# Exp sums moved first, w_proj multiplied with the gate row, and Silu for the last four tiles

**Trace summary.** How to read it: one execution, slowest core, us unless ns; L and a number is a source line. 1 busy time by engine, 2 the same in 40 slices (tenths; PEclk the granted TensorE clock), 3 DMA queues, 4 the chain that set the end, 5 groups by cost and what they waited for, 6 DMA issues and landing times. The chain is left out here.

```text
span 385.8 us, 8044 instructions; the slowest of 8 cores (382.6 to 385.8 us)
## 1 busy us (share of the span) xinstructions
PE 353.1 (92%) x2713; PEld 240.0 (62%) x2713; DVE 277.7 (72%) x546; ACT 251.4 (65%) x386; POOL 205.7 (53%) x323
## 2 busy tenths in 40 slices
PE   6898889899999999999999998899999989879982
PEld 6896345336444574676657766575777657778751
DVE  5541479687947785655988949796989897788950
ACT  1443888999998988946787876567656774223220
POOL 8312564413161639654987596667476657462710
PEclk9885999999999999999999999999999999999996
DMA  6963544654562130336025222001002001100001
GB/s 172 286 167 71 112 113 97 165 120 92 139 171 55 41 71 3 74 81 149 20 59 138 60 68 43 10 9 58 7 10 70 3 8 37 31 1 28 2 29 36
DMA packets 27575, 27.97 MB, mean 73 GB/s; under 512 B 8678, under 2 KB 19588, under 8 KB 27524
## 3 DMA queue, kind: packets, MB, share of 16 engines
q1 hardware_dynamic: 27524, 27.36, 29.2%
HBM read 10.30 MB, written 2.11 MB: 32 GB/s over the span
## 5 line engine op out<-in xcount | busy, mean ns | idle before, releaser
L1270 ACT ACTIVATE prob<-psS 128x1024 f32<-128x1024 f32 (+2 forms) x160 | 146.1, 940 | 41.8 <-PE psY L1821 24.0
L1096 POOL TENSOR_SCALAR_AFFINE_SELECT prob<-prob 128x128 f32<-128x128 f32 (+1 forms) x176 | 64.5, 394 | 70.0 <-ACT prob L1270 69.4
L1821 PE MATMUL psY<-prob,v_ones 128*17 128x256 f32 (+1 forms) x960 | 80.2, 429 | 5.5 <-POOL prob L1096 5.0
L1758 PE MATMUL psW<-wgu,xqT 128*128 128x352 f32 x384 | 73.8, 334 | 8.2 <-DVE tanh_g L1564 3.4
L1758 PEld LDWEIGHTS psW<-wgu,xqT 128*128 128x128 f32 x384 | 60.6, 188 | 19.3 <-issue 10.4
L1801 PE MATMUL psS<-qst,kst 64*128 64x256 f32 (+1 forms) x480 | 67.4, 362 | 1.7 <-ACT prob L1270 0.7
L1801 PEld LDWEIGHTS psS<-qst,kst 64*128 64x128 f32 x480 | 37.3, 186 | 46.4 <-issue 28.5
L1821 PEld LDWEIGHTS psY<-prob,v_ones 128*17 128x17 f32 x960 | 18.8, 96 | 34.9 <-POOL prob L1096 12.5
L857 DVE SCALAR_TENSOR_TENSOR arena<-step,arena 128x704 f32<-128x704 bf16 (+1 forms) x22 | 25.1, 1140 | 9.0 <-ACT step L852 8.7
L847 DVE SCALAR_TENSOR_TENSOR arena<-arena,by_blocks 128x704 f32<-128x704 f32 (+1 forms) x30 | 29.1, 970 | 1.0
L1758 PE MATMUL psW<-hT,wqkv 128*128 128x512 f32 x96 | 27.6, 427 | 1.1 <-DVE hT L1473 1.1
(11 more groups left out here) (150 smaller groups left out, 537.3 us busy)
## 6 DMA issues: line engine op xcount, KB each, us to landing
kst<-parts_k SPq DMA_DIRECT2D x48, 128.0 KB, 2.4
qst<-parts_q SPq DMA_DIRECT2D x48, 128.0 KB, 2.5
x_norm<-x SPq DMA_DIRECT2D x4, 512.0 KB, 5.8
x_res<-x SPq DMA_DIRECT2D x8, 256.0 KB, 3.1
out<-x_res SPq DMA_DIRECT2D x8, 256.0 KB, 2.1
y_all<-y_raw SPq DMA_DIRECT2D x48, 32.0 KB
prob<-w_mod SPq DMA_DIRECT2D x1, 1024.0 KB, 12.1
rows<-mod_dram SPq DMA_DIRECT2D x4, 256.0 KB, 3.7
```

The lines of the kernel that those rows point to most:

```text
L1096: ins = nc.gpsimd.affine_select(out=tile, in_=tile, compare_op=ALU.is_ge, fill=0.0, base=0, pattern=[[0, places], [1, P]], channel_multipl ...
L1270: nc.scalar.activation(weights(n, sg, g, kb, r), score_banks(n, sg, g, kb, r), ACT.Exp, scale=D ** -0.5).then_inc(exped, 1)
L1758: last = nc.tensor.matmul(out_ap, *((a, w) if weight_moves else (w, a)), start=(i == 0), stop=(i == len(todo) - 1))
L1821: last = nc.tensor.matmul(psY[j * M:j * M + D + 1, off:off + w], v_ones[:, kb, g * GH + j, :], weights(n, sg, g, kb, r)[:, t, i * w:(i + 1 ...
```

**Old kernel.**

| what | value |
|---|---|
| time, median of 3 runs | 387.49 us |
| the profiled execution's own time | 387.56 us |
| its span, slowest core | 385.8 us |
| spans of the eight cores | 382.6 to 385.8 us |
| TensorE matmul busy | 353.1 us, 92% |
| VectorE busy | 277.7 us, 72% |
| ScalarE busy | 251.4 us, 65% |
| GpSimd busy | 205.7 us, 53% |
| granted TensorE clock, share of full | 0.967 to 0.986 |

**Reference program.**

```python
sa, ca, ga, sb, cb, gb = rows of silu(c) @ w_mod          # ga, gb kept at least 0.25 in size
h = layernorm(x) * (1 + ca) + sa
x = x + ga * (causal_attention(h @ w_attn + b_attn) @ w_proj + b_proj)
h = layernorm(x) * (1 + cb) + sb
x = x + gb * fp4_linear(silu(fp4_linear(h, w_gate)) * fp4_linear(h, w_up), w_down)
```

**Patch.**

- SyncE moves a group's Exp sums before its four y pieces, with a semaphore of their own, and VectorE's reciprocal waits for the sums alone.
- GpSimd makes w_proj times the gate row once per batch (`w_gated`). The projection takes that matrix, and VectorE's two operations on its result become one.
- The gates of the last four tiles (tiles 4 to 7 of batch 1) use ScalarE's Silu. VectorE's operation behind Tanh goes, and a factor 2 is put in where VectorE multiplies with gb; that operation is now scalar_tensor_tensor for all tiles.

```diff
+                sp.dma_start(y_sums[:, i % (NSEG * NG), 0:sum_cols(sg)], y_raw[D:P:M, 0:many]).then_inc(sums_moved, 16)
                 for j in range(GH):
                     row = (g % 2) * GH * D + j * D
                     sp.dma_start(y_all[row:row + D, g // 2, tokens], y_raw[j * M:j * M + D, 0:many]).then_inc(y_moved, 16)
-                sp.dma_start(y_sums[:, i % (NSEG * NG), 0:sum_cols(sg)], y_raw[D:P:M, 0:many]).then_inc(y_moved, 16)
...
+            def w_gated_(n):
+
+                pool.wait_ge(loaded["wproj"], 16)
+                pool.wait_ge(gates_loaded, (n + 1) * 16)
+                if n:
+                    wait_bank(pool, written, n - 1, ("proj", NPAIR - 1))
+                nc.gpsimd.tensor_tensor(wproj_gated[:, :, :], wproj[:, :, :],
+                                        rows[:, 0, :].unsqueeze(1).to_broadcast([P, CC, C]), ALU.mult).then_inc(w_gated, 1)
...
             def gate(n, t, s):
...
+                if in_silu(n, t):
+                    nc.scalar.activation(tanh_g[:, k % 2, :], bank(n, "gate", t, s)[:, 0:GUW], ACT.Silu
+                                         ).then_inc(bank_read(n, "gate", t, s), 1)
+                    return
                 nc.scalar.activation(tanh_g[:, k % 2, :], bank(n, "gate", t, s)[:, 0:GUW], ACT.Tanh, scale=0.5
                                      ).then_inc(tanhed, 1)
...
             def y_recip_(n, g, sg):
                 i = y_unit(n, sg, g)
-                dve.wait_ge(y_moved, (i + 1) * (GH + 1) * 16)
+                dve.wait_ge(sums_moved, (i + 1) * 16)
...
             def proj(n, p):
 
                 wait_bank(dve, written, n, ("proj", p))
-                dve.wait_ge(gates_loaded, (n + 1) * 16)
-                at_least(dve, res_attn, n * NPAIR + p)
-                if n + p == 0:
-                    wait_bank(dve, written, 0, *(("w_T", k) for k in range(4 * CC)))
-                nc.vector.tensor_tensor(pr_gated, bank(n, "proj", p).rearrange("p (t c) -> p t c", t=2),
-                                        rows[:, 0, :].unsqueeze(1).to_broadcast([P, 2, C]), ALU.mult
-                                        ).then_inc(bank_read(n, "proj", p), 1)
                 dve.wait_ge(res_biased, n * NPAIR + p + 1)
-                wait_bank(dve, read, n, ("proj", p))
-                nc.vector.tensor_tensor(res_pair(n, p), res_pair(n, p), pr_gated, ALU.add).then_inc(res_attn, 1)
+                nc.vector.tensor_tensor(res_pair(n, p), bank(n, "proj", p).rearrange("p (t c) -> p t c", t=2),
+                                        res_pair(n, p), ALU.add).then_inc(bank_read(n, "proj", p), 1)
```

More of the change, by code:

```diff
@@ L65 @@
     "act": (
[L66 to L69, removed]
+        "nTTqqnrVVvssvvsqsvqsTsTrsbssysssbrVssyssqsbqswrsssywVbssnsvrssbswysqswssbsqsssTswwsTsvwvvwbrssVs"
+        "yVsqsbssqswsswsswsvsnwrsysslssssxqsssqssXlTssrvggyssTsgxsasgssVssssshsXsrhsasgsqvyVshvhssrqsyssg"
+        "sssrlssagssyqvsgsxrhsysqsshXsgslrassygssvshshrgssxyassvssrgsyssXshshasrvsgygsssalhhsgsrssygxsshs"
+        "sXhsasgrssygslsahhssgssxghhrsyssXasssgshlgshyrssasgxsgssssaXyhhgghaghlgxXhhgaghaghghhahh"),
     "dve": (
@@ L72 @@
         "hQhogyqndhuhyrnqdptgusrlgoyqpuxgryXuhtqhQsrgulogxdunhhysyrXdgruogunQshphroguytgyusdohlgrhuxdgXhu"
-        "sQhgrptogunyusdlhohgxyduXrghnyuhsQopdytguhlrgusxhoXgungusydQhhogguyduhnsptoghlxugXDudQsguogusdeo"
-        "gugusdfoHddR"),
+        "sQhgrptogunyusdlhohgxyduXrghnyuhsQopdytguhlrgusxhoXgungusydQhhouyduhnsptohlxuXDudQsuousdeouusdfo"
+        "HddR"),
     "pool": (
-        "nansstssssssssssssssssssnsssssssssssssssssssssssnsssssssessesssldsxsssssslssssdsssesssxoshssssss"
-        "sosshssrsssrssslssessosshssdxssssslsssohssrssdsssrsoxsssshesssswsohlsrsssssoshsrdssxesssolshssss"
-        "orhrsssssdsxsessohlssrsssoshsdxsssroherolhrohrohrr"),
+        "nansstssssssssssssssssssnsssssssssssssssssssssssnssssssspessesssldsxsssssslssssdsssesssxoshsssss"
+        "ssosshssrsssrssslssessosshssdxssssslsssohssrssdsssrsoxsssshpesssswsohlsrsssssoshsrdssxesssolshss"
+        "ssorhrsssssdsxsessohlssrsssoshsdxsssroherolhrohrohrr"),
     "sp": (
@@ L128 @@
 Laid = namedtuple("Laid", "H D CC NT NPAIR NH HT FFC FFP half_rows GUW GU_FIRST NGU HQ_CHUNKS GH NG NM M "
-                          "PLACES MODS ROWS PASSES PR_RING RES_RING in_fp32 FP32_TILES QUANTS NBANKS SEGMENTS NSEG last_block last_segment segment_of "
+                          "PLACES MODS ROWS PASSES PR_RING RES_RING in_fp32 FP32_TILES in_silu SILU_TILES QUANTS NBANKS SEGMENTS NSEG last_block last_segment segment_of "
                           "STEPS STEP NS queries units diagonal UNITS_TO MASKS_TO NU step_of units_to masks_to qk_before plan")
@@ L158, in make_plan @@
     FP32_TILES = 4
+    SILU_TILES = 4
     QUANTS = 2 * FFC // 2
@@ L379, in pair @@
                 add('sp', b, name, (), after)
+        if p == 0:
+            add('pool', b, 'w_gated', (), [('sp', b, 'load_gates'), ('sp', 0, 'load_x', 1)]
+                + ([('pe', b - 1, 'proj', NPAIR - 1)] if b else []))
         add('sp', b, 'load_res', (p,), raw)
@@ L382, in pair @@
         add('pe', b, 'proj', (p,), [('dve', b, 'y_norm', gg, segment_of(b, p)) for gg in range(2)] + [('pool', b,
-            'res_bias', p)], bank_until=('dve', b, 'proj', p))
-        add('dve', b, 'proj', (p,), [('pe', b, 'proj', p), ('pool', b, 'res_bias', p)] + know(('pe', 0, 'w_T',
-            6 * CC - 1)))
+            'w_gated'), ('pool', b, 'res_bias', p)], bank_until=('dve', b, 'proj', p))
+        add('dve', b, 'proj', (p,), [('pe', b, 'proj', p), ('pool', b, 'res_bias', p)])
         add('dve', b, 'ln2_stats', (p,), [('dve', b, 'proj', p)] + know(('act', ago[0], 'ln2', ago[1])))
@@ L406, in in_fp32, with in_silu @@
         return b % B == B - 1 and t >= NT - FP32_TILES
+    def in_silu(b, t):
+        return b % B == B - 1 and t >= NT - SILU_TILES
     def tile(b, t):
         i = b * NT + t
+        silu_by = 'act' if in_silu(b, t) else 'dve'
         def ago(n):
@@ L418, in tile @@
                 (k + 1) // (NT * NGU), 'up') + divmod((k + 1) % (NT * NGU), NGU), ('pe', ago(2)[0], 'hq_T',
-                ago(2)[1], 1)), bank_until=('dve', b, 'gate', t, s))
+                ago(2)[1], 1)), bank_until=(silu_by, b, 'gate', t, s))
             add('pe', b, 'up', (t, s), [('pe', b, 'gate', t, s)], bank_until=('dve', b, 'up', t, s))
             add('act', b, 'gate', (t, s), [('pe', b, 'gate', t, s)] + know(slot))
-            add('dve', b, 'gate', (t, s), [('act', b, 'gate', t, s)])
-            add('dve', b, 'up', (t, s), [('dve', b, 'gate', t, s), ('pe', b, 'up', t, s)] + know(('pe', ago(2)[0],
+            if not in_silu(b, t):
+                add('dve', b, 'gate', (t, s), [('act', b, 'gate', t, s)])
+            add('dve', b, 'up', (t, s), [(silu_by, b, 'gate', t, s), ('pe', b, 'up', t, s)] + know(('pe', ago(2)[0],
                 'hq_T', ago(2)[1], 1)))
@@ L472, in make_plan @@
         GU_FIRST=GU_FIRST, NGU=NGU, HQ_CHUNKS=HQ_CHUNKS, GH=GH, NG=NG, NM=NM, M=M, PLACES=PLACES, MODS=MODS,
-        ROWS=ROWS, PASSES=PASSES, PR_RING=PR_RING, RES_RING=RES_RING, in_fp32=in_fp32, FP32_TILES=FP32_TILES,
+        ROWS=ROWS, PASSES=PASSES, PR_RING=PR_RING, RES_RING=RES_RING, in_fp32=in_fp32, FP32_TILES=FP32_TILES, in_silu=in_silu, SILU_TILES=SILU_TILES,
         QUANTS=QUANTS, NBANKS=NBANKS, SEGMENTS=SEGMENTS, NSEG=NSEG, last_block=last_block,
@@ L490, in adaln_block @@
     in_fp32, FP32_TILES = laid.in_fp32, laid.FP32_TILES
+    in_silu, SILU_TILES = laid.in_silu, laid.SILU_TILES
     QUANTS, NBANKS, SEGMENTS, NSEG, last_block, last_segment, segment_of, STEPS = (
@@ L514, in adaln_block @@
         wproj = sb("wproj", [CC, C])
+        wproj_gated = sb("wproj_gated", [CC, C])
         wgu = [sb(f"wgu{i}", [CC, 2 * FF], F32R) for i in range(2)]
@@ L568, in adaln_block @@
         hid = arena[:, 0:2 * FFP].rearrange("p (i n) -> p i n", i=2)
-        h2, pr_gated = (arena[:, 2 * FFP + 2 * i * C:2 * FFP + 2 * (i + 1) * C].rearrange(
-            "p (i n) -> p i n", i=2) for i in range(2))
+        h2 = arena[:, 2 * FFP:2 * FFP + 2 * C].rearrange("p (i n) -> p i n", i=2)
         tanh_g = sb("tanh_g", [2, GUW])
@@ L618, in adaln_block @@
         stacked = [[sem(f"stacked_{a}{g}") for g in range(NG)] for a in "qk"]
-        y_moved, max_moved = sem("y_moved"), sem("max_moved")
+        y_moved, sums_moved, max_moved = sem("y_moved"), sem("sums_moved"), sem("max_moved")
         recip_moved = sem("recip_moved")
@@ L627, in adaln_block @@
             sem(k) for k in ("cols_made", "attn_hi", "attn_lo", "rows_made", "outputs_cleared"))
-        pads_cleared, w_hi, weights_made, places_set, w_wholed = (
-            sem(k) for k in ("pads_cleared", "w_hi", "weights_made", "places_set", "w_wholed"))
+        pads_cleared, w_hi, weights_made, places_set, w_wholed, w_gated = (
+            sem(k) for k in ("pads_cleared", "w_hi", "weights_made", "places_set", "w_wholed", "w_gated"))
```

(28 more changed lines are left out.)

**Effect.** Faster: a run takes 1.0% less time than it did.

The changed kernel took 383.5 us (median of 7 runs, 382.5 to 385.2); the kernel before took 387.54 us in the same comparison (7 runs, 386.32 to 388.77). The ratio is 0.9898, with a 95% interval of 0.9871 to 0.9924: the change made the kernel 4.0 us, or 1.0%, faster. (Medians are over all runs of a kernel, ratios leave disturbed runs out, so the two can differ by some tenths of a per cent.)

A forecast was written before the change was run, and what follows sets the result against it. TensorE was taken to bound most of the span, and a chain mostly over VectorE the end. 387.5 - 1.9 (that chain) - 1.0 (the stall in the bulk) = 384.6 us, range 382.4 to 387.2.

The forecast's parts named there:

- the stall in the bulk: At 237.45 us, rounding L857 took 4.16 us beside GpSimd's copy; half a chance that it goes, counted 1.0 us.
- the two gates on the chain: Gates at 353.10 and 355.53 us lose L1564 of 0.52 us each on the chain ending last: 1.0 us together.
- other shorter VectorE work: From 280 to 322 us, removed VectorE work stays hidden behind busy TensorE unless TensorE waits for it; nothing counted.
- The last pair: In the tail, one projection eviction operation fewer gives 0.7 us; the gate at 346.13 us, holding up L857, about 0.2.
- The earlier sums: Reciprocal about 2 us forward, but the last normalization at 332.71 us comes straight behind L1593: counted as nothing.
- The table load: ScalarE's load for Silu, 1.3 us, before the gate at 325.81 us; up to 1.3 us late there, mostly slack.
- GpSimd's product: GpSimd gains two multiplications of about 1.3 us; no cost for them in the forecast sum.
- The way to the other side: GpSimd's products delay VectorE and TensorE 1.3 us per batch, table load adds 1.3 before 332 us: 389.5 us; slower 0.07.

**Why the prediction was right, and where it was off.**

The forecast was a gain of 2.9 us, 384.6 us; the gain was 4.0 us, 383.5 us. The direction was right. The sum came near partly by luck, since two wrong terms made up for each other: the stall in the bulk was counted at 1.0 us and the stretch with it gave 2.8, and the two gates on the chain were counted at 1.0 us and gave nothing. Most of the gain, 2.8 of 4.0 us, came from the bulk, where the forecast had put 1.0 of its 2.9.

**The main cause, a stall in the bulk: foreseen, but its size was missed.** Near 237 us GpSimd's 3.49 us copy of the down weights started 0.07 us ahead of VectorE's FP4 rounding, which then took 4.16 us instead of 0.89, and TensorE waited 2.21 us for VectorE. The forecast gave this stall half a chance to go and counted 1.0 us. It went on all eight cores: with the projection's two VectorE operations made one, the rounding starts 0.7 us earlier, ahead of the copy, and takes 1.05 us. From the first projection of batch 1 to the last Exp the kernel needs 83.25 us instead of 86.02, 2.8 us less. Moving only the copy one operation later in the kernel before, with no work removed, took 1.8 us off that stretch (386.32 us in all, ratio 0.9952). The same move in the changed kernel took nothing off (383.28 us), so it is the same stall. By these two moves the stall itself is worth about 2.3 us of the 2.8 (an estimate, if the move costs 0.4 us in both kernels), and other shorter VectorE work about 0.5, a term that the forecast put at nothing since TensorE bounds the kernel there. What each part does was measured: with the projection change alone the kernel took 383.94 us, with the earlier sums and Silu alone 387.45 us beside 387.65 us of before.

The Trainium skill, page "SBUF — State Buffer", section "Who interferes with whom", states that a VectorE instruction with two SBUF inputs contends with a GpSimd instruction that reads SBUF, and that the order of issue decides who blocks. The traces agree: the rounding reads two SBUF tensors, and started behind the copy it ended 0.74 us behind the copy's end. The pair at 354 us shows both orders: with GpSimd's copy of the steps 0.07 us ahead it took 0.77 us and the rounding 1.45, with the rounding 0.05 us ahead the rounding took 0.89 us and GpSimd's copy 1.47.

**The last pair: right.** The forecast took 0.7 us for the second projection operation and 0.2 us for a gate operation ahead of the last pair's rounding. Measured from the last projection to the last xqT: 16.11 us before, 15.11 after, and 15.31 with the projection change alone. So 0.8 us is the projection and 0.2 us Silu.

**The two gates on the chain: wrong.** The forecast counted 1.0 us for the gate operations of 0.52 us at 353.10 and 355.53 us, since the chain that ended last ran through them. From the last xqT to TensorE's last gate and up both kernels need 10.19 us: nothing was gained. Before, GpSimd's copy of the rounded steps (0.77 us) started first and VectorE's rounding took 1.45 us; after, VectorE was early enough to start first and GpSimd's copy took 1.47 us. GpSimd's next product starts 5.6 us behind the last xqT in both, and the transposes wait for GpSimd. At the next tile's steps VectorE was then 0.96 us earlier, and lost 0.95 us again in two operations beside GpSimd's (0.62 us instead of 0.19, and 2.04 instead of 1.52). The step that failed is that a piece on the chain is worth its length: here the order between the two engines changed, and not the end of the pair.

**The earlier sums: right at zero.** In the last segment the reciprocals come earlier, but the normalization stays behind the same transposed-h operation in VectorE's order; from the last Exp to the last projection it is 14.99 us before and 14.97 after.

**The table load: right.** In a timeline of the changed kernel it stands between the last hqT and the first Silu, and no wait grew behind it:

```profile
323.42 1.28 ACT L1326 ACT_TABLE_LOAD   x1
...
324.72 0.47 ACT L1326 ACTIVATE tanh_g<-psW 128x352 f32<-128x352 f32 x1
```

The Trainium skill, page "ScalarE activation tables: per-element evaluation and per-set limits", section "What a function is on this engine", puts two functions of different sets one table load of 1283 ns apart; the trace agrees, with 1.28 us for the load and the Silu 1.30 us behind the load's start. TensorE's lead over the kernel before stays at 2.8 us through this part.

**GpSimd's product: right that it is cheap.** The way to the other side, 1.3 us of delay per batch, did not come: without the product (the gate row left out) the changed kernel took 384.1 us, and the product used nowhere in the kernel before left it at 387.86 us beside 387.65. It may not be quite free: in both kernels the stretch from the first projection to the middle one is 0.4 us longer with it in the median, which is less than the cores of one execution differ. The second product, of 1.73 us instead of the 1.3 forecast, does not move the copy behind it by more than 0.1 us.

**What to carry to other kernels.**

Look in the timeline for an instruction that took far longer than others of its form, and at what its neighbour engine started just before it; here one such case of 4.16 us against 0.89 was worth more than all the work removed from the tail (about 2.3 us against 1.0), and a change of one letter in the order of one engine got nearly half of the gain. When a shorter VectorE stream brings an operation ahead of a GpSimd one, ask which of the two the critical engine waits for in the end: near 237 us that gave 2.3 us, at 354 us nothing. Price a stall by what the slow engine's stretch gives back, not by the stall alone, and look at every core and not only at the median: a wait of TensorE can cost clock on some of them. When a forecast comes near, check its terms one by one, as two of them may be wrong in opposite directions.

**What the runs showed of the hardware that was not expected.**

A shift of one engine by 0.7 us decided whether an instruction took 1.05 or 4.16 us, and the meeting was stable: the rounding started 0.07 or 0.08 us behind the copy on all eight cores of the kernel before, and did so again with a product of 1.73 us put ahead of the copy. Small instructions show the same stretching: VectorE's 128x2 operation on the variance took 1.57 us beside the copy when the copy was moved, and 0.17 us in the kernel before, and the 128x44 one at 354.16 us of the changed kernel 0.62 us beside GpSimd's product, and 0.19 before.

The stall near 237 us cost more than its wait on some cores. In the kernel before all eight waited 2.2 us there. On three of them the granted clock of TensorE then fell to its lower level, and the next 17 down matmuls took 3.4 to 3.7 us instead of 2.27. Core 0, timeline and stage:

```profile
239.78 1.19 PE L1758 MATMUL psW<-wgu,xqT 128*128 128x352 f32 x6 [2.21 <-DVE tanh_g L1564]
...
242.00 3.42 PE L1758 MATMUL psW<-wdown,hqT 128*128 128x256 f32 x17
```
```profile
240.00:245.00 5.00, 5.00 (x33) 4.33 (x33) 4.25 (x15) 1.66 (x3) 3.94 (x5) 0.66 0.05 12
```

Core 4 at the same place:

```profile
244.21 2.27 PE L1758 MATMUL psW<-wdown,hqT 128*128 128x256 f32 x17
```
```profile
242.00:247.00 5.00, 4.69 (x47) 3.80 (x51) 4.20 (x15) 1.66 (x3) 4.33 (x6) 1.00 0.05 14
```

With the unused product, and a wait of 2.24 to 2.27 us, seven of eight cores fell (3.0 to 3.5 us for the same matmuls). With the sums and Silu alone, and a wait of 2.2 us, none did. In the five kernels without the wait none fell there. So the changed kernel also got rid of this loss; which cores fall was not explained by any run.

With the sums and Silu alone, four of the eight cores took 16.84 to 17.20 us from the last projection to the last xqT, where three took 15.9. The slow four ran at a lower granted TensorE clock for a part of it. From core 7, its timeline and its busy time by stage (granted clock third from the end):

```profile
346.94 1.89 PE L1772 MATMUL psW<-wgu,xqT 128*128 128x352 f32 x6 [1.83 <-DVE arena L1588]
```
```profile
340.00:352.00 12.00, 9.77 (x62) 9.20 (x60) 8.27 (x16) 3.08 (x7) 5.58 (x6) 0.86 0.03 10
```

From core 0, the same two views:

```profile
342.55 1.20 PE L1772 MATMUL psW<-wgu,xqT 128*128 128x352 f32 x6 [1.75 <-DVE arena L1588]
```
```profile
340.00:352.00 12.00, 9.49 (x61) 8.57 (x61) 10.03 (x18) 3.82 (x7) 3.21 (x4) 1.00 0.06 22
```

On core 7 the six matmuls took 1.89 us behind an idle time of 1.83 us, with a granted clock of 0.86 in the stage; a mean between the two levels, 2.4 and 1.2 GHz. On core 0 the same six took 1.20 us behind 1.75 us, at 1.00. The core shown of the kernel before had idled 1.41 us there. Of the five cores that idled 1.83 us, four fell to the lower level and one did not, so the idle time alone does not settle it, and what does was not tested. The 0.2 us that Silu gives on VectorE thus went, on four cores, with a loss of 0.9 to 1.3 us on TensorE's clock. In the changed kernel no core shows this: all eight took 15.10 to 15.13 us. In the same way the last down projection took 3.02 us on some cores and 4.71 on others: the longer time on 3 of 8 cores before and on 4 of 8 after, so it was no part of the gain.
